# Second attention of an early-fusion block: the causal mask added by VectorE while it takes the row maxima, with another order of steps

## What was changed

The mask products go: each maxima chunk is one product per key head. `above` becomes a 128x512 f32 tile: 384 columns of zeros, set by GpSimd, and then the 128 columns of the mask. In the last chunk of a row tile VectorE adds the fitting window of this tile to each bank and takes the minimum of the negated sums with one `tensor_tensor_reduce` per bank, which also writes the negated sums back to PSUM. Chunks that are not the last keep the one reduction over two banks. The list of turns and the lags are other ones. The counts of the setup's semaphore rise by one.

```diff
-        above = sb("above", [P, P], FR)
+        above = sb("above", [P, HALF])
...
+            put(above[:, 0:CW], 0.0)
...
-            dve.tensor_copy(above[:, :], above_f).then_inc(p_consts, 1)
+            dve.tensor_copy(above[:, CW:HALF], above_f).then_inc(p_consts, 1)
...
                             banks.fill(k, bs_max, upto(bs_max, u + 1))
-                            last = j == count - 1
                             m = pe.matmul(PS[:, k, 0:wide], qT[:, p, tile(t)], kT[:, g, wide * j:wide * j + wide],
-                                          start=True, stop=not last)
-                            if last:
-                                off = t * P - wide * j
-                                diag = P if t < NT - 1 else wide - off
-                                m = pe.matmul(PS[:, k, off:off + diag], identr[:, :], above[:, 0:diag],
-                                              start=False, stop=True)
+                                          start=True, stop=True)
                         m.then_inc(bs_sum, 1)
...
-                        k, _ = yr.next_two()
+                        pair = yr.next_two()
...
-                        dve.tensor_reduce(dst, PS[:, k:k + 2, 0:(wide if t else P)], AX.X, ALU.max, negate=True)\
-                            .then_inc(bs_max, 1)
+                        if j < count - 1:
+                            dve.tensor_reduce(dst, PS[:, pair[0]:pair[0] + 2, 0:wide], AX.X, ALU.max, negate=True)\
+                                .then_inc(bs_max, 1)
+                        else:
+                            off, wide = t * P - wide * j, (wide if t else P)
+                            for g, k in enumerate(pair):
+                                m = dve.tensor_tensor_reduce(PS[:, k, 0:wide], PS[:, k, 0:wide],
+                                                             above[:, CW - off:CW - off + wide], -1.0, 3.4e38,
+                                                             ALU.add, ALU.min, accum_out=dst[:, g:g + 1])
+                            m.then_inc(bs_max, 1)
...
         TURNS_OF_A_BATCH = (
-            "w1 x2 u1 w1 u1 v2 w1 u2 x1 w1 y2 x1 u1 x1 u1 x1 u1 v1 x1 w1 x2 w1 x1 y1 u1 w1 x1 u2 y1 u1 w1 u5 "
...
+            "x1 w1 x1 w2 u2 v1 u3 x1 v1 u6 x1 u1 w2 v1 x1 w1 x1 u1 v1 u6 v1 u1 v1 u1 w1 u1 w1 v1 w2 u1 w1 v1 "
...
-        BEHIND = {"x": 0, "u": 20, "y": 76, "v": 75, "w": 61}
+        BEHIND = {"x": 0, "u": 45, "y": 77, "v": 87, "w": 72}
```

More of the change, by code:

```diff
@@ L463, in first_loads @@
             load(a_c[:, :], prelu_a.broadcast_to([P, 1]), "tok")
-            sp.wait_ge(p_set, 2)
+            sp.wait_ge(p_set, 3)
             sp.dma_start(H[0:LAST, NTI, :], txt[0:1, :, :].rearrange("a t f -> (a t) f")).then_inc(x_in, 16)
@@ L557, in first_weights @@
                 dve.tensor_scalar(fold_a[hs, 0:1], ident[hs, C * h + C - 1:C * h + C], -1.0, None, ALU.add)
-            dve.wait_ge(p_set, 4)
+            dve.wait_ge(p_set, 5)
             dve.wait_ge(p_pe, 2)
```

## What the kernel has to compute

```python
h = _rmsnorm(x, ln1_w)
q, k, v = ...                                   # 4 query heads, 2 key/value heads of 16; rotary
scores = jnp.einsum('bhtd,bhsd->bhts', q, k) / jnp.sqrt(jnp.float32(HD))
causal = jnp.tril(jnp.ones((Tx, Tx), dtype=bool))
scores = jnp.where(causal[None, None], scores, jnp.float32(-1e+30))
att = jax.nn.softmax(scores, axis=-1)
y = jnp.einsum('bhts,bhsd->bhtd', att, v).transpose(0, 2, 1, 3).reshape(Bx, Tx, Cx)
```

## The kernel as it stood

| | before |
|---|---|
| median of 3 runs | 1388.65 us (1385.95 to 1389.72) |
| profiled execution: time, span | 1390.31 us, 1388.6 us |
| TensorE products (PE) busy | 1264.9 us, 91% |
| TensorE weight loads (PEld) busy | 924.0 us, 67% |
| VectorE (DVE) busy | 951.5 us, 69% |
| ScalarE (ACT) busy | 726.4 us, 52% |
| GpSimd (POOL) busy | 606.5 us, 44% |
| mean granted TensorE clock | 0.981 |

### One profiled run, no edit

The page is one execution under the profiler, slowest core; times in us unless marked ns, Lnnn a source line. Parts: engine busy times, 40 slices in busy tenths (PEclk is TensorE's granted clock), DMA queues, the critical chain, the costliest instruction groups (busy, mean ns, idle before and its releaser), DMA issues.

```text
span 1388.6 us, 22776 instructions
## 1 busy us (share of the span) xinstructions
PE 1264.9 (91%) x8011; PEld 924.0 (67%) x8011; DVE 951.5 (69%) x2107; ACT 726.4 (52%) x1456; POOL 606.5 (44%) x624
## 2 busy tenths in 40 slices
PE   4686989899998999999999999999999999998876
PEld 3464657676776767676776767677676767666554
DVE  2444766796759867697658967597668967598253
ACT  3333356554665456554656456564656446552642
POOL 1601441466217651457216662367315652262244
PEclk9988999999999999999999999999999999999998
DMA  5100000320013100230012200230002200130032
GB/s 163 36 0 9 1 1 1 82 89 14 10 36 96 54 9 1 76 92 18 9 36 85 64 9 1 59 99 27 9 20 91 75 9 1 47 105 26 9 100 83
DMA packets 65384, 60.81 MB, mean 44 GB/s; under 512 B 30456, under 2 KB 64184, under 8 KB 65272
## 3 DMA queue, kind: packets, MB, share of 16 engines
q1 hardware_dynamic: 64120, 55.17, 13.9%
q10 hardware_dynamic: 1152, 4.19, 0.9%
HBM read 56.79 MB, written 2.55 MB: 43 GB/s over the span
## 4 chain that ended last, share of the span: by engine, by line
PE 63%; DVE 13%; issue 7%; ACT 6%; POOL 5%; DMA 4%; SPq 2%; POOLq 0%; DVEq 0%; ACTq 0%
PE PS L698 13%; PE PS L699 11%; PE PS L1326 6%; PE PS L1382 6%; PE PS L1364 5%; PE PS L837 4%; PE PS L759 4%; PE PS L1469 4%; PE PS L693 4%; DMA ring_y<-w_rows 3%; DVE ring_y L1820 2%; DVE nmp_y L1618 2%; ACT ring_y L1519 2%; POOL ring_y L1931 2%; DVE region L1169 2%
## 5 line engine op out<-in xcount | busy, mean ns | idle before, releaser
L1931 POOL TENSOR_TENSOR ring_y<-ring_y 128x384 f32<-128x384 f32 (+3 forms) x264 | 271.8, 1045 | 202.6 <-DVE ring_y L1820 139.6
L1519 ACT ACTIVATE ring_y<-PS 128x668 f32<-128x668 f32 (+5 forms) x288 | 182.2, 669 | 88.5 <-PE PS L1364 87.8
L1584 ACT ACTIVATE ring_y<-PS 128x384 f32<-128x384 f32 (+3 forms) x264 | 124.2, 476 | 147.0 <-PE PS L699 140.1
L1279 POOL TENSOR_TENSOR ring<-ring,gT 128x512 f32<-128x512 f32 x128 | 162.8, 1291 | 84.9 <-ACT ring L912 84.2
L1618 DVE TENSOR_REDUCE nmp_y<-PS 128x2 f32<-128x736 f32 (+4 forms) x176 | 168.9, 990 | 40.6 <-PE PS L1331 21.7
L698 PE MATMUL PS<-fT,w_s 128*128 128x384 f32 (+2 forms) x528 | 184.9, 352 | 1.2 <-DVE ring_y L1820 0.8
L699 PE MATMUL PS<-fT,w_s 128*128 128x384 f32 (+2 forms) x528 | 173.7, 331 | 0.0
L1820 DVE TENSOR_TENSOR ring_y<-PS,ring_y 128x384 f32<-128x384 f32 (+3 forms) x264 | 136.8, 530 | 38.8 <-ACT ring_y L1584 35.2
L1326 PE MATMUL PS<-kT,qT 128*128 128x368 f32 (+5 forms) x480 | 144.0, 380 | 10.3 <-DVE ring_y L1820 5.5
L1364 PE MATMUL PS<-qT,kT 128*128 128x334 f32 (+2 forms) x576 | 138.0, 333 | 5.3 <-ACT ring_y L1519 3.3
L698 PE MATMUL PS<-qa,ka 128*128 128x384 f32 (+2 forms) x344 | 133.9, 391 | 1.2 <-ACT qb L941 0.6
(11 more groups left out here) (239 smaller groups left out, 2593.8 us busy)
## 6 DMA issues: line engine op xcount, KB each, us to landing
ring_y<-w_rows SPq DMA_DIRECT2D x48, 192.0 KB
ring_y<-w_rows SPq DMA_DIRECT2D x24, 167.0 KB
ring_y<-w_rows SPq DMA_DIRECT2D x16, 189.0 KB
ring_y<-w_rows SPq DMA_DIRECT2D x16, 186.0 KB
ring_y<-w_rows SPq DMA_DIRECT2D x16, 135.0 KB
ring_y<-w_rows SPq DMA_DIRECT2D x16, 132.0 KB
ring_y<-w_rows SPq DMA_DIRECT2D x16, 129.0 KB
qp<-in_L_tok_d_gamma_batched ACTq DMA_DIRECT2D x4, 512.0 KB, 4.4
```

Of the source, the lines that this page charges most:

```text
L1279: pool.tensor_tensor(ring[:, n % 6, :], ring[:, n % 6, :], gT[:, n % NTI, half(n // NTI)], ALU.mult)\
L1519: act.activation(heads_of(u // 2)[0:key, :, p, keep:WIDTH[c]], PS[0:key, k:k + 2, keep:WIDTH[c]], ACT.Exp, scale=HD ** -0.5).then_inc(bx_e ...
L1584: act.activation(ring_y[0:GW[g], u % 4, 0:wide], PS[0:GW[g], k, 0:wide], ACT.Silu).then_inc(e_silu, 1)
L1931: pool.tensor_tensor(hid[0:gw, u % HIDS, 0:wide], ring_y[0:gw, u % 4, 0:wide], hid[0:gw, u % HIDS, 0:wide], ALU.mult)\
```

## A guess before measuring

TensorE was taken to bound the kernel between filling and draining. 1388 us less 32 for the mask products, plus 9 for gain lost in waits, gave 1365 us; the forecast was 1364 us, range 1345 to 1386.

## Timing with the edit

Change in run time: +0.33%.

The changed kernel takes 1394.39 us, the median of 20 runs (1386.86 to 1399.71), against 1389.28 us (1385.95 to 1395.03, 20 runs) before: 1.0033 of the time before, 95% interval 1.0022 to 1.0045, or 5 us slower. 288 products are gone from TensorE and nothing was won. The 20 runs of the changed kernel lie 13 us apart, and they go with the mean granted clock of TensorE: the five at 0.980 or 0.981 took 1386.9 to 1390.6 us, the eight at 0.975 or less 1393.6 to 1399.7 us.

What follows compares the result with a forecast made beforehand.

Steps and rivals of the forecast that it cites:

- TensorE sets the pace: Between filling and draining: TensorE's products busy 277.24 of 288.00 us in two mid-kernel batches, VectorE 217.16 us, 75%.
- the new order: Changed list of turns and lags: not priced from rows, each chain's work unchanged, 10 us allowed either way.
- The price of a mask product: Maxima steps on TensorE: about 0.11 us each from spacing of starts, 288 x 0.11 = 32 us, 4 us per batch.
- The term for VectorE: Last chunks of maxima: 0.14 us more for each of 144 steps, 20 us; VectorE at 79% of a batch.
- The rival with the time on the other side: Fused add-and-minimum on PSUM takes about 1 us, VectorE gains 150 us, TensorE waits for banks: about 1405 us; slower 0.14.

## Looking back

### Why the prediction was wrong

The prediction held that TensorE sets the pace, so that 288 mask products less would give 32 us, of which VectorE's dearer steps would take a quarter to a third, 9 us, with nothing for the new order; about 1364 us. Measured were 1394.4 against 1389.3 us. Term by term the runs gave 13.4 us for the products instead of 32, 14.2 us for VectorE's work instead of 9, and 3.8 us for the new order instead of nothing.

**The main cause.** In the maxima steps VectorE is so close behind TensorE that each waits for the other, and work taken from the one and given to the other costs what it gave. With the mask products left out and nothing put in their place the kernel took 1376.4 us, 13.4 less than before; with the mask then added on VectorE, in the order of before, 1390.6 us, 14.2 more. VectorE's busy time had risen by 18.5 us, and 0.77 of it came out. That VectorE's time is enough for this, without a bank held longer by the step itself, is shown by reductions added to VectorE that hold no bank and have no reader: 26.2 us more of VectorE's busy time cost 20.3 us, again 0.77. The waits follow it: over the whole run TensorE's weight loads stood waiting for VectorE's maxima for 18.1 us before, 35.2 us with no mask, 48.6 us with the mask on VectorE, and 0.5 us when VectorE read half of the columns (waits of over 0.15 us). Not all of it arose in the middle. In the profiled executions, 18.5 us apart, the six middle maxima stretches grew by some 7 us, at full clock throughout; most of the rest fell in the first and the last batch and the steps behind it, where TensorE's clock was also at its lower level (1.2 GHz) for longer, 81.6 us over the whole run against 57.3 us.

**The price of a mask product was read at one place, a dear one.** The prediction took 0.06 us until the next product and 0.05 us of delay for the one behind it, 0.11 us for all 288. Side by side, interval by interval, the mean saving with the products left out was 54 ns where a mask product had stood, 15.5 us for all. The second of a step's two products saves the 0.11 us at about half of the places; the first, which another score product follows, about 0.06 us. At these two prices the 144 steps would give 144 x 0.17 = 24 us, an estimate; a quarter of the 32 us was misread from the start. Part of the other 8 us went into waits: at one place TensorE lost 0.65 us to a wait for VectorE's maxima in five of the eight batches.

**"TensorE sets the pace" was true only while it had the mask products.** The prediction read it from 277 us busy of 288. In a middle batch, halving the columns of VectorE's maxima shortened the maxima stretch from 56.5 to 56.0 us only, so with the mask products TensorE did set the pace there. Without them the stretch became 55.2 us, not 52.5 as 36 products at 0.11 us promise: after 1.3 us TensorE met banks that VectorE's reductions still held, and its weight loads waited for them 3.2 us in such a stretch instead of 1.1. In the last batch, where few other steps fill in, VectorE set the pace already before: half the columns shortened that stretch by 5.3 us, the mask products left out by 0.5 us. In the first batch both engines' work counted (4.3 and 3.2 us, some of it through the clock).

**The term for VectorE was right in size, and wrong in what it costs.** The prediction said 20 us of VectorE time and counted 9 us of it as lost, the rest as covered, since VectorE would be at 79% of a batch. Measured were 18.5 us more busy time, of which 14.2 us came out. The average over a batch hid the stretch that matters: in the maxima stretch of a middle batch VectorE was busy 85% before and 90% with the mask, in that of the last batch 95% before. The recorded durations would have misled the other way: 578 ns twice and 141 ns twice against 955 ns. The starts say otherwise. VectorE's timeline of the mask on VectorE in the order of before:

```profile
644.94 0.95 DVE L1614 TENSOR_REDUCE nmp_y<-PS 128x2 f32<-128x768 f32 x1
645.81 0.56 DVE L1619 CUSTOM_DVE_ANT_0 PS<-PS,above 128x384 f32<-128x384 f32 x1
646.28 0.14 DVE L1619 DVE_READ_ACCUMULATOR2_ANT nmp_y<- 128x1 f32 x1
646.28 0.60 DVE L1619 CUSTOM_DVE_ANT_0 PS<-PS,above 128x384 f32<-128x384 f32 x1
646.79 0.14 DVE L1619 DVE_READ_ACCUMULATOR2_ANT nmp_y<- 128x1 f32 x1
```

One reduction over two banks of 384 columns holds VectorE for 0.87 us until the next start (644.94 to 645.81), two fused operations for 0.98 us (645.81 to 646.79), and the reads of the accumulator start together with what follows: 0.11 us more per step at this width, about 16 us for 144, which agrees with the 18.5 us of busy time. The Trainium skill, "Perfetto Trace Analysis", section "Optimizing Scalar/DVE Operations", says that part of a recorded VectorE instruction overlaps the next one; this trace agrees, with 0.95 us recorded and 0.87 us to the next start.

**The new order was allowed 10 us either way, and it costs.** With the mask left on TensorE it took 1397.4 us, 7.5 more than before; with the mask on VectorE 3.8 more than the same in the old order; without a mask nothing (1376.5 and 1376.4). Together with the mask, 3.8 and 0.7 us are the 4.5 us by which the changed kernel is slower in these runs. One mechanism is plain in the trace of the changed kernel. VectorE:

```profile
613.83 3.59 DVE L1234 TENSOR_TENSOR hi_lo_u<-region 128x288 f32<-128x288 f32 x1
617.35 0.81 DVE L1614 TENSOR_REDUCE nmp_y<-PS 128x2 f32<-128x640 f32 x1
```

GpSimd at that time:

```profile
611.23 5.03 POOL L1280 TENSOR_TENSOR ring<-ring,gT 128x512 f32<-128x512 f32 x4
616.23 0.88 POOL L1934 TENSOR_TENSOR ring_y<-ring_y 128x334 f32<-128x334 f32 x1
```

TensorE (in brackets the idle time before a product, and what ended it):

```profile
618.22 0.90 PE L1326 MATMUL PS<-kT,qT 128*128 128x320 f32 x2 [2.29 <-DVE nmp_y L1614]
618.91 0.63 PE L699 MATMUL PS<-qa,ka 128*128 128x512 f32 x1
```

and the granted clock around it (last but two of the columns):

```profile
618.20:620.00 1.80, 1.78 (x6) 1.14 (x8) 1.80 (x9) 0.00 (x0) 0.24 (x1) 0.50 0.14 51
620.00:622.00 2.00, 2.00 (x6) 0.66 (x8) 1.19 (x5) 0.04 (x1) 1.50 (x2) 0.50 0.13 49
622.00:624.00 2.00, 2.00 (x7) 0.49 (x4) 0.00 (x0) 0.56 (x1) 1.27 (x1) 0.50 0.07 24
624.00:626.00 2.00, 2.00 (x15) 1.97 (x14) 0.96 (x1) 1.51 (x4) 0.00 (x0) 0.88 0.00 0
626.00:640.00 14.00, 14.00 (x76) 9.70 (x74) 13.58 (x37) 6.53 (x13) 10.44 (x10) 1.00 0.14 33
```

An addition of 288 columns, all in SBUF, takes VectorE 3.59 us while GpSimd works through the last three of these five operations; its mean was 446 ns before and 2486 ns here. The maxima behind it come late, TensorE stands 2.29 us, and then its clock is granted at 0.50, the lower level of 1.2 GHz, for some 6 us: a product of 512 columns is recorded with 0.63 us, where 0.39 is usual. The Trainium skill, "SBUF — State Buffer", section "SBUF: two separate sides", says that VectorE operations with two SBUF inputs and GpSimd share a pair of ports, which one of them holds while the other waits; the trace agrees, 3.59 us beside GpSimd's work. The long addition stands also in the new order without the mask on VectorE (mean 2195 ns with the mask products, 2372 ns with no mask), where no middle maxima stretch fell below a clock of 1.00. In the changed kernel four of six did, and these four were together 10.3 us longer than four of the shortest one, 53.6 us; 2.6 us of that is the longer wait itself, 2.3 us in three of them instead of 1.4. From its first score product to the next batch's the third batch, at full clock, took 158.0 us, and the four with the fall 159.6 to 161.7 us; with the mask on VectorE in the old order it was 157.9 to 158.7 us. So in this execution the lower clock and the longer waits make the whole difference between the two orders in mid-kernel, and the 20 timed runs point the same way: the five at a mean granted clock of 0.980 or 0.981 took 1386.9 to 1390.6 us, no more than the kernel before, the eight at 0.975 or less 1393.6 to 1399.7 us. That is a correlation; no run took the collision away, so its share of the 3.8 us is not shown by an experiment.

With the mask left on TensorE the new order lengthens the period of a batch by 1.9 us, nearly all of it without a product on TensorE, and the same collision stands there: in each of the six middle batches TensorE waits about 1.5 us for the maxima behind the long addition.

```profile
781.41 0.41 PE L1326 MATMUL PS<-kT,qT 128*128 128x320 f32 x1 [1.50 <-DVE nmp_y L1618]
```

But without a mask the new order has the same wait, 1.7 us, and is no slower than the old one, so the wait alone does not settle why the order costs 7.5 us there; that stays open.

**The rival with the time on the other side** was a fused operation of about 1 us, which would fill VectorE up and make TensorE wait for banks, 1405 us. Its mechanism, TensorE waiting for banks that VectorE holds, was the right kind, but the operation is not slow: 0.51 us from start to start for 384 columns was enough.

### What to carry to other kernels

Work moved from the engine that sets the pace to one close behind it may give nothing, well before the second is full: read both engines' busy shares in the stretch where the work lies, not over a batch, and take the larger of the two engines' times after the move as a lower bound only. Here it was 54.0 us of TensorE in the middle stretch, with VectorE at 50.8 us, and the stretch took 56.6 us. Read a saving from starts at many places rather than one, since neighbours decide what a short product costs. Before a new order of steps goes in with such a change, run the two apart: here the one gave nothing, and the other cost 3.8 or 7.5 us beside a mask and nothing without one.

### What the runs showed of the hardware

VectorE's fused add-and-minimum reads its accumulator with an instruction of its own, 0.14 us as recorded, which starts together with the next operation and adds nothing to the spacing of starts (0.47 and 0.51 us for 384 columns from and to PSUM; a plain addition of this width from PSUM has 0.47 us in the changed kernel). Beside GpSimd's back-to-back operations of 0.9 to 1.3 us, a VectorE addition with both inputs in SBUF took 2.7 to 3.6 us in the six middle batches, where it takes 0.45 us in the old order.

In the changed kernel all three waits of TensorE of 2.3 us behind that addition were followed by 3.4 to 6.8 us at the lower clock, and one of the three waits of 1.4 us; twelve waits of 1.5 to 1.7 us at the same place, in the two kernels with the new order and no mask on VectorE, were followed by none in the maxima stretch. With the same wait of 1.4 us the stretch took 55.2 us with the fall and 53.6 us without, so a fall of the clock can cost as much again as the wait before it.
